# The transpose of the softmax probabilities: from TensorE and PSUM to the DMA engines

## The edit

The PE transposes and their copies out of PSUM are gone. Right after the exps of a tile, SP issues one DMA transpose for each 128x128 piece, from PSA or PSB to the same four buffers. There are 4 per block, so 80 per head and 1280 in all. The product with V stays at its place in TensorE's order and reads the buffers that the DMAs filled. Nothing else changes.

```diff
-                def ptav(idx, j):
+                def ptav_dmat(idx, j):
                     R = RJ[j]
-                    base = 0 if idx % 2 == 0 else 4
+                    P = PSA.ap() if idx % 2 == 0 else PSB.ap()
+                    pds = []
+                    for rr in range(R):
+                        pdst = PTS4[_seq[0] % 4]
+                        _seq[0] += 1
+                        for sub in range(4):
+                            src2 = P[:, (rr * 4 + sub) * 128:(rr * 4 + sub + 1) * 128]
+                            dst2 = pdst[:, sub * 128:(sub + 1) * 128]
+                            OP("sp", lambda s, d=dst2, sr=src2: s.dma_start_transpose(
+                                d, sr),
+                               reads=[src2], writes=[dst2],
+                               label=f"pt{hh}_{j}_{rr}_{sub}")
+                        pds.append(pdst)
+                    return pds
+
+                def ptav_av(idx, j, pds):
+                    R = RJ[j]
                     r2 = idx % 2
...
-                        def trp(t, pb=pb, rr=rr, P=P):
...
-                                last = t.transpose(
...
-                        if _seq[0] % 2 == 0:
-                            OP("dve", lambda v, pb=pb, d=pdst: v.tensor_copy(
...
-                            OP("act", lambda a, pb=pb, d=pdst: a.activation(
...
                 prev = None
                 prev2 = None
+                pdmap = {}
                 for idx, j in enumerate(QORD):
                     s_group(idx, j)
                     softmax_max(idx, j)
                     if prev2 is not None:
                         evac_ae(*prev2)
                     if prev is not None:
-                        ptav(*prev)
+                        ptav_av(*prev, pdmap[prev[0]])
                     softmax_exp(idx, j)
+                    pdmap[idx] = ptav_dmat(idx, j)
```

More of the change, by code:

```diff
@@ L512, in ptav @@
+                def ptav_av(idx, j, pds):
+                    R = RJ[j]
                     r2 = idx % 2
-                    P = PSA.ap() if base == 0 else PSB.ap()
                     avb = psf[:, 7 * 512 + r2 * 128:7 * 512 + (r2 + 1) * 128]
-                    def mk_tr(rr):
-                        pb = base + rr
-                        def trp(t, pb=pb, rr=rr, P=P):
-                            last = None
-                            for sub in range(4):
-                                last = t.transpose(
[L523 to L529, removed]
-                        if _seq[0] % 2 == 0:
-                            OP("dve", lambda v, pb=pb, d=pdst: v.tensor_copy(
[L532 to L535, removed]
-                            OP("act", lambda a, pb=pb, d=pdst: a.activation(
[L537 to L541, removed]
@@ L543, in mk_av @@
-                    def mk_av(rr, pdst):
+                    for rr in range(R):
+                        pdst = pds[rr]
                         def avm(t, rr=rr, R=R, pdst=pdst, hp=hp, avb=avb):
@@ L555, in mk_av @@
                            label=f"av{hh}_{j}_{rr}")
[L557 to L562, removed]
                 _seq = [0]
```

## What the kernel has to compute

```python
x = L0_attn_X
x = x + attn(layernorm(x), Wq, bq, Wk, bk, Wv, bv, Wo, bo)
x = x + ffn(layernorm(x), wq_gate, s_gate, wq_up, s_up, wq_down, s_down)
# attn: Q, K scaled by 128**-0.25 each, causal mask
scores = einsum('bqhd,bkhd->bhqk', Q, K)
attn = softmax(scores)
out = einsum('bhqk,bkhd->bqhd', attn, V)
# ffn: silu(gate) * up, weights are integers minus 128 times a scale
```

## Baseline

| | |
|---|---|
| median time | 2577.89 us (2575.86 to 2579.92, 2 runs) |
| profiled execution, its time | 2581.11 us |
| profiled execution, span of its slowest core | 2579.6 us |
| PE busy | 2082.5 us (81%) |
| DVE busy | 780.7 us (30%) |
| ACT busy | 704.0 us (27%) |
| spans of the eight cores | 2555.4 to 2579.6 us |

### Its profile

How to read it: one execution, slowest core, us unless ns; L and a number is a source line. 1 busy time by engine, 2 the same in 40 slices (tenths; PEclk the granted TensorE clock), 3 DMA queues, 4 the chain that set the end, 5 groups by cost and what they waited for, 6 DMA issues and landing times.

```text
span 2579.6 us, 31316 instructions; the slowest of 8 cores (2555.4 to 2579.6 us)
## 1 busy us (share of the span) xinstructions
PE 2082.5 (81%) x12000; PEld 1121.6 (43%) x12000; DVE 780.7 (30%) x1508; ACT 704.0 (27%) x1556; POOL 95.5 (4%) x175
## 2 busy tenths in 40 slices
PE   1895758776675877677676877898999999999999
PEld 1445435353543545354343433343444444434444
DVE  4424231303223131322303333232233223323222
ACT  2333442524435252443515300111011102201210
POOL 0000000000000000000000000111011001100100
PEclk9997878788787888888788888899999999999999
DMA  7573020020201002020111110566066316714622
GB/s 208 141 165 103 1 36 6 1 42 1 42 1 25 17 1 42 1 42 1 25 33 25 33 49 33 101 117 118 1 115 114 57 30 103 124 31 82 116 56 115
DMA packets 29667, 151.75 MB, mean 59 GB/s; under 512 B 3392, under 2 KB 3472, under 8 KB 16976
## 3 DMA queue, kind: packets, MB, share of 16 engines
q0 software_dynamic: 23760, 107.79, 24.5%
q1 hardware_dynamic: 5760, 41.95, 4.5%
HBM read 248.82 MB, written 8.39 MB: 100 GB/s over the span
## 4 chain that ended last, share of the span: by engine, by line
PE 72%; DVE 8%; ACT 8%; DMA 6%; issue 5%; POOL 0%; DVEq 0%; ACTq 0%; POOLq 0%
PE PS L832 12%; PE PS L773 12%; PE PS L803 11%; PE PS L400 9%; PE PS L425 9%; PE PS L346 4%; PE PS L635 4%; ACT PSA L496 4%; PE PS L548 4%; DVE SM L475 3%; DMA A<-wvp 3%; PE PS L461 2%; DVE BNS L277 2%; PE PS L522 2%; ACT PTS L536 1%
## 5 line engine op out<-in xcount | busy, mean ns | idle before, releaser
L475 DVE TENSOR_REDUCE SM<-PS 128x1 f32<-128x512 f32 x320 | 204.7, 685 | 562.8 <-PE PS L461 561.7
L400 PE MATMUL PS<-A 128*128 128x256 bf16 x2048 | 239.7, 283 | 39.0 <-DMA A<-wvp 37.6
L425 PE MATMUL PS<-A 128*128 128x512 bf16 x1024 | 238.9, 388 | 35.2 <-ACT A L436 22.3
L832 PE MATMUL PS<-A 128*128 128x512 bf16 x1024 | 245.8, 383 | 16.6 <-DVE A L819 16.6
L400 PEld LDWEIGHTS PS<-A 128*128 128x128 bf16 x2048 | 207.1, 101 | 71.0 <-issue 40.3
L803 PE MATMUL PS<-A 128*128 128x512 bf16 x960 | 209.8, 379 | 0.0
L773 PE MATMUL PS<-A 128*128 128x512 bf16 x896 | 198.8, 383 | 2.9 <-DVE A L725 2.9
L784 ACT ACTIVATE A<-PS,SGP 128x512 f32<-128x512 f32 x88 | 60.5, 687 | 487.6 <-PE PS L773 473.0
L548 PE MATMUL PS<-A,PTS 128*128 128x128 bf16 x640 | 77.6, 261 | 140.1 <-DVE PTS L531 77.8
L496 ACT ACTIVATE PSA<-PS,SM 128x512 bf16<-128x512 f32 x224 | 151.1, 685 | 96.1 <-DVE SM L484 95.3
L425 PEld LDWEIGHTS PS<-A 128*128 128x128 bf16 x1024 | 99.2, 100 | 158.1 <-issue 56.3
(11 more groups left out here) (107 smaller groups left out, 2202.9 us busy)
## 6 DMA issues: line engine op xcount, KB each, us to landing
A<-xown SPq DMA_DIRECT2D x16, 1024.0 KB, 5.2
A<-x SPq DMA_DIRECT2D x16, 1024.0 KB, 8.8
A<-wgp POOLq DMA_DIRECT2D x16, 1024.0 KB, 8.9
A<-wup POOLq DMA_DIRECT2D x16, 1024.0 KB, 9.0
A<-wdp POOLq DMA_DIRECT2D x32, 512.0 KB, 11.5
A<-wqp POOLq DMA_DIRECT2D x8, 1024.0 KB, 11.5
A<-wvp POOLq DMA_DIRECT2D x8, 1024.0 KB, 12.8
A<-wkp POOLq DMA_DIRECT2D x8, 1024.0 KB, 17.6
```

What stands on the lines that cost most here:

```text
L400: last = t.matmul(bankw(b, 256), h1F[:, c * 2048 + kt * 128:c * 2048 + (kt + 1) * 128], wvbuf[:, c * 256:(c + 1) * 256], start=(c == 0), s ...
L425: last = t.matmul(bank(6), wkbuf[:, c * 256 + hp * 128:c * 256 + (hp + 1) * 128], h1F[:, c * 2048 + kt * 512:c * 2048 + (kt + 1) * 512], s ...
L475: OP("dve", lambda v, rr=rr, base=base, r2=r2: v.reduce_max(sm(24 + 4 * r2 + rr), bank(base + rr), axis=AX.X), reads=[bank(base + rr)], wr ...
L832: last = t.matmul(bank(b), aF[:, k * 1024 + tt * 128:k * 1024 + (tt + 1) * 128], wd_tile(k)[:, dm * 512:(dm + 1) * 512], start=(k == 0), s ...
```

## Measured

Run time went up by 39.7%.

The changed kernel takes 3669.34 us in the median of 11 runs, beside 2578.36 us for the kernel before. In more than half of these runs one die ran longer at a lower clock; the comparison uses the others, which lie at 3592 to 3621 us. Their ratio to the kernel before is 1.397, with a 95% interval of 1.392 to 1.403: 40% slower. The profiled execution took 3620.67 us, and its slowest core spans 3619.1 us.

The account below looks back on a forecast made before the run. The prediction took SP's queue of DMA transposes to set the attention stage's pace, with TensorE waiting: 1280 + 250 = 1530 us in place of 783, 747 more, so 2578 + 747 = 3325 us, 8 times in 10 between 2650 and 4800.

Parts of the forecast that it names:

- the pauses of the queue: Attention stage, SP's queue: drains about once per two tiles, 64 times, each for one landing of 3.9 us: 250 us.
- 1.0 us per transpose: Attention stage, SP's queue: estimated pace between bounds of 0.5 and 3.9 us; 1280 DMA transposes take 1280 us.
- the forecast's 1530 us: Attention core of scores, softmax and products with V: 1280 + 250 us in place of 783, or 747 more.
- at most 335 us to win: Attention stage, TensorE: 141 us of transposes and some 194 us of waits for PSUM copies removed, both on the path.
- transposes at 0.3 us each: Rival, attention stage: queue needs 384 us, hides under scores and softmax, about 2300 us; faster by over 2% had chance 0.05.
- the half that the forecast took as unchanged: Attention stage: half of the K projections, 128 us with their waits, which the change was said to leave alone.

## Afterwards

### Why the prediction was right, and what its sum had wrong

The forecast was 3325 us, slower, within 2650 to 4800; the compared runs took 3592 to 3621 us. It said that the queue of DMA transposes would set the pace of the attention stage, with TensorE waiting, and it does. What the forecast gave as the grounds for the price of one transpose, and for the pauses of the queue, was wrong.

**The main cause: SP needs about 1.28 us to issue each DMA transpose, and there are 1280 of them.** That is 1638 us in a core of scores, softmax and products that took 783 us before. With one transposing DMA for each block of 512 keys in place of four, the same bytes through 320 instructions, the kernel took 2671.55 us: 920 us of the attention stage's 1011 us of growth were gone. The instruction held SP for 1.18 us with four times the data.

**The price is one of instructions, not of bytes or pieces.** Three kernels whose SP issuing adds up to about 819 us took nearly the same time, although they move different amounts in different ways:

| transposes | instructions x pace | time |
|---|---|---|
| four per block, as changed | 1280 x 1.28 = 1638 us | 3592 to 3621 us |
| two per block, all data | 640 x 1.28 = 819 us | 2969 us |
| half of the pieces left out | 640 x 1.28 = 819 us | 2931 us |
| plain copies of all pieces | 1280 x 0.64 = 819 us | 2978 us |
| one per block, all data | 320 x 1.28 = 410 us | 2672 us |

The three times in the middle rest on one run each. Issuing from a second engine beside SP was not tried.

By the Trainium skill, "DMA: Bandwidth & Descriptors", Rules for kernel authors, many small transfers should be coalesced into one large one. The runs agree: 3592 to 3621 us with 32 KB pieces, 2672 us with 128 KB. The Trainium skill, on the same page, Issuing engines are not separate DMA queues, says that initiating a DMA usually takes the sequencer little time relative to the DMA itself. Here the measurement differs: 1.19 us of issue beside 2.3 us to landing, and the issue sets the pace.

**The term that was mis-sized: 1.0 us per transpose.** The forecast divided the landing of a 1024 KB transfer, 3.9 us, by eight under way, 0.5 us, and chose 1.0 us as near that bound because a piece is small. Both grounds were wrong. Issue, not landing, sets the pace, so about two are under way at 2.3 us each; and size doesn't lower it. The term measured 1638 us in place of 1280, 358 us more. That it came so near was in good part luck: the issue price isn't in its grounds at all.

**The pauses of the queue were over-sized, and of another kind.** The forecast had the queue drain 64 times for 3.9 us, 250 us, once per two tiles, because the buffers are four and the next scores stand behind the product with V. The core beyond the issue pace is 1805 - 1638 = 167 us. In the head looked at, 80 pieces took 105.6 us without such drains, and the queue then rested 7.9 us until the next head's first exps; 16 such rests, two in each of eight pairs of heads, would make 126 us. With 16 buffers and the product with V one tile later, so that nothing stands behind it, the rest between heads stayed at 7.8 us and the kernel still took 3561.7 us, only about 1% less.

These two errors, +358 and -83 us, make the 275 us by which the core exceeded the forecast's 1530 us, and account for nearly all of the 267 us that the forecast lacks to the fastest run.

**The work that was taken off TensorE was not won.** The forecast put its 141 us of transposes and 194 us of waits for their copies on the path, at most 335 us to win, and said that transposes at 0.3 us each would give about 2300 us. One DMA per block is 1.28 / 4 = 0.32 us per piece, and the kernel took 2671.55 us, 3.6% slower than before: TensorE waited 353 us for the DMAs before its products with V. Most of these waits are short, with a usual landing of 2.4 us. But 103 us are seven waits of 11 to 23 us, one after each issue of the next pair's weight loads, when a transpose held SP for up to 15.8 us in place of 1.18, and around one of them transposes landed only after 19.1 us. That the loads cause this was not tested.

Only when the product with V was moved one tile later as well did the kernel come to 2541 us, 1.4% under the kernel before. Even there the attention core took 773 us, 10 us less than before; the V projections, which no longer wait for their weights, gave 35 us; in part that wait has only moved into the core, where it shows as the next number. Before its products with V, TensorE still waited 91 us behind the weight loads and 153 us for ACT's evacuation of earlier products. Busy times and waits that are added up aren't a gain: taken out, they leave room for the next wait. How the 298 us of the bound that are missing divide among these waits, the clock and DVE was not tested.

**Not in the forecast: TensorE's clock.** In the attention stage the granted clock, a mean of the two levels of 1.2 and 2.4 GHz, fell from 0.83 to 0.63 while TensorE's idle time before the products with V rose from 210 to 1286 us. The mean matmul of the K projections went from 388 to 447 ns, and the 960 of them were busy for 47 us more; the half that the forecast took as unchanged grew by 24 us. The V projections gave back 35 us, since 37.6 us of waits for their weights were gone: between the first two pairs, for instance, the load is issued 31 us ahead of the first matmul that needs it, in place of 13. The 24 and the 35 us nearly cancel, which is why the sum came out without them.

### What to carry to other kernels

Before work moves to DMAs, multiply their number by what one issue costs the issuing queue, and compare that with the stage it must hide in: here 1280 x 1.28 us against 783 us. Make each transposing instruction as large as its shape allows before anything else; 128x512 cost no more to issue than 128x128. A transpose that leaves TensorE also turns a short wait into a landing of over 2 us, so the consumer has to be moved later too, with buffers for it. Then look at which large loads are under way at the same time, and at what the stage's own core has won, apart from its neighbours: here it was 10 us.

### What the runs showed of the hardware

- A DMA transpose from SP holds its queue for a median of 1.19 us at 128x128, 1.24 us at 128x256 and 1.18 us at 128x512, and lands in a median of 2.3 to 2.4 us at all three sizes.
- Just after 1024 KB weight loads were issued from GpSimd, single transposes of 128x512 held SP for up to 15.8 us and landed in up to 24.8 us.
- A plain 32 KB copy between SBUF buffers holds SP for 0.55 us and lands in 1.8 us.
- SP's start-to-start pace exceeds the issue itself by 0.08 to 0.09 us: 1.27 us beside 1.19 for the transpose, 0.64 beside 0.55 for the copy.
